# A mixture-of-experts kernel: the order of its first units, and one transpose of the mixing weights

### Which function is being tuned?

```python
var = jnp.mean(x * x, axis=-1, keepdims=True)
xn = rms_w * (x * jax.lax.rsqrt(var + EPS))
gate = xn @ wg_W + wg_b + (genre_embed @ gg_W + gg_b)
gate_w = jax.nn.softmax(gate, axis=-1)
topk_w, topk_i = jax.lax.top_k(gate_w, TOP_K)
cw = jnp.sum(jax.nn.one_hot(topk_i, E) * topk_w[..., None], axis=-2)
h1 = jax.nn.relu(jnp.einsum('bsh,ehm->bsem', x, W1) + b1)     # 128 -> 256
h2 = jax.nn.relu(jnp.einsum('bsem,emn->bsen', h1, W2) + b2)   # 256 -> 256
out_e = jnp.einsum('bsen,enh->bseh', h2, W3) + b3             # 256 -> 128
cond = jnp.einsum('bseh,bse->bsh', out_e, cw)
out = x + (fp8_gemm(bf16(cond), kernel) + bias)
```

### What does the change do?

There are four edits and a shorter warm-up. The first half of x is transposed into two banks (two tiles in each), and split in two pieces; the second half's transposes move behind unit 0's layer 1. In unit 0, the four matmuls that need only the high part of x come first, then the transpose of the biases, then the two with the low part. The transposes that bring the logits back to tokens move from before unit 0's layer 2 into it, between its matmuls with the high part of h1 and those with the low part. The mixing weights are kept as [token, expert, tile], so that one transpose of 128 x 64 takes the place of eight of 128 x 8, and one copy that of two; on VectorE, `h2_low(0)` moves ahead of the last steps of the mixing weights. The warm-up has 5 matmuls instead of 6.

```diff
-WARM_UP = 6
+WARM_UP = 5
...
-        cw = sb("cw", [P, T, E], F32)
-        cwT = sb("cwT", [E, T * P], F32)
+        cw = sb("cw", [P, E, T], F32)
+        cwT = sb("cwT", [E * T, P], F32)
...
+        X0_PARTS = ((0, HT // 2, misc[0]), (HT // 2, HT, z2[1]))
...
-            sp.wait_ge(cwT_ready, 2)
-            sp.dma_start(cw_rows, cwT[:, :]).then_inc(cw_rows_stored, 16)
+            sp.wait_ge(cwT_ready, 1)
+            sp.dma_start(cw_rows.rearrange("e (t q) -> (e t) q", q=P), cwT[:, :]).then_inc(cw_rows_stored, 16)
...
             high_part(0, 0)
-            for h in range(2):
-                act.wait_ge(xT_ready, h + 1)
-                act.activation(x_hi[:, h, :], misc[h][:, :], ACT.Copy).then_inc(x_hi_ready, 1)
+            for i, (t0, t1, bank_of) in enumerate(X0_PARTS):
+                act.wait_ge(xT_ready, i + 1)
+                act.activation(x_hi[:, 0, t0 * P:t1 * P], bank_of[:, 0:(t1 - t0) * P], ACT.Copy).then_inc(x_hi_ready, 1)
+            act.wait_ge(xT_ready, 3)
+            act.activation(x_hi[:, 1, :], misc[1][:, :], ACT.Copy).then_inc(x_hi_ready, 1)
             high_part(1, 0)
...
-            x_low(0)
+            for i, (t0, t1, bank_of) in enumerate(X0_PARTS):
+                x_low(0, t0 * P, t1 * P, bank_of, i + 1)
...
-            x_low(1)
+            x_low(1, 0, N, misc[1], 3)
...
             choose(rest, second, chosen2)
+            h2_low(0)
             link(dve.tensor_tensor(chosen1[:, :, :], chosen1[:, :, :], chosen2[:, :, :], ALU.add))
             dve.wait_ge(prob_ready, 1)
             link(dve.reduce_sum(prob_sum[:, :], prob[:, :, :], AX.X))
-            dve.tensor_tensor(cw[:, :, :], prob[:, :, :], chosen1[:, :, :], ALU.mult)
+            dve.tensor_tensor(chosen1[:, :, :], prob[:, :, :], chosen1[:, :, :], ALU.mult)
             link(dve.reciprocal(prob_inv[:, :], prob_sum[:, :]))
-            dve.tensor_tensor(cw[:, :, :], cw[:, :, :], per_token(prob_inv), ALU.mult).then_inc(cw_ready, 1)
-
-            h2_low(0)
+            dve.tensor_tensor(cw[:, :, :].rearrange("p e t -> p t e"), chosen1[:, :, :], per_token(prob_inv), ALU.mult)\
+                .then_inc(cw_ready, 1)
+
             h1_low(2)
-            for h in range(2):
-                dve.wait_ge(cwT_ps, h + 1)
-                dve.tensor_copy(cwT[:, h * N:(h + 1) * N], misc[h][0:E, :]).then_inc(cwT_ready, 1)
+            dve.wait_ge(cwT_ps, 1)
+            dve.tensor_copy(cwT[:, :], misc[0][0:E * T, 0:P]).then_inc(cwT_ready, 1)
             h2_low(1)
...
-            def early_layer2(s):
+            def early_layer2(s, between=None):
...
+                if between is not None:
+                    between()
                 pe.wait_ge(h1_lo_ready, s + 1)
...
-            transpose_x(0)
-            transpose_x(1)
+            pe.wait_ge(x_loaded[0], 16)
+            for part_of in X0_PARTS:
+                transpose_x(*part_of)
+
+
+            pe.wait_ge(w_lo_ready[0], 1)
+            pe.wait_ge(x_hi_ready, 2)
+            for m in range(MT):
+                hi, lo = (w[0][:, 0, 0, m * P:(m + 1) * P] for w in (w_hi, w_lo))
+                pe.matmul(z1[m][:, :], hi, x_hi[:, 0, :], start=True, stop=False)
+                pe.matmul(z1[m][:, :], lo, x_hi[:, 0, :], start=False, stop=False)
             pe.wait_ge(bias_loaded, 48)
             pe.transpose(z2[0][:, 0:NB + E], bias_rows[:, :], ident[0:NB + E, 0:NB + E]).then_inc(bias_cols_ps, 1)
-            pe.wait_ge(x_hi_ready, 1)
-            layer1(0)
-
-            pe.wait_ge(wg_split, 1)
-            pe.wait_ge(x_hi_ready, 2)
-            for h in range(2):
+            pe.wait_ge(x_lo_ready, 2)
+            for m in range(MT):
+                hi = w_hi[0][:, 0, 0, m * P:(m + 1) * P]
+                pe.matmul(z1[m][:, :], hi, x_lo[:, 0, :], start=False, stop=True).then_inc(z1_ready, 1)
+
+            pe.wait_ge(x_loaded[1], 16)
+            transpose_x(HT, T, misc[1])
+
+            def gate(h):
...
+            pe.wait_ge(wg_split, 1)
+            gate(0)
+            pe.wait_ge(x_hi_ready, 3)
+            pe.wait_ge(x_lo_ready, 3)
+            gate(1)
             layer1(1)
...
+            def token_logits():
+                pe.wait_ge(genre_lhs_ready, 2)
+                pe.matmul(misc[1][:, 0:E], genre_lhs[:, :], genre_rhs[:, :], start=True, stop=True).then_inc(gate_bias_ps, 1)
+                pe.wait_ge(logitsT_ready, 2)
+                for c in range(T):
+                    last = pe.transpose(misc[0][:, c * E:(c + 1) * E], logitsT[0:E, c * P:(c + 1) * P], ident[0:E, 0:E])
+                last.then_inc(logits_ps, 1)
+
             pe.wait_ge(bias_cols_ready, 1)
-            early_layer2(0)
+            early_layer2(0, token_logits)
             layer1(2)
             early_layer2(1)
...
                     pe.wait_ge(cw_ready, 1)
-                    for h in range(2):
-                        for c in range(HT):
-                            last = pe.transpose(misc[h][0:E, c * P:(c + 1) * P], cw[:, h * HT + c, :], ident[:, :])
-                        last.then_inc(cwT_ps, 1)
+                    pe.transpose(misc[0][0:E * T, 0:P], cw[:, :, :].rearrange("p e t -> p (e t)"), ident[:, :])\
+                        .then_inc(cwT_ps, 1)
                 layer2(s)
```

More of the change, by code:

```diff
@@ L484, in per_token, with x_low @@
                 return v[:, :].unsqueeze(2).to_broadcast([P, T, E])
-            def x_low(h):
-                dve.wait_ge(x_hi_ready, h + 1)
-                dve.tensor_tensor(x_lo[:, h, :], misc[h][:, :], x_hi[:, h, :].bitcast(F32), ALU.subtract)\
+            def x_low(h, c0, c1, of, n):
+                dve.wait_ge(x_hi_ready, n)
+                dve.tensor_tensor(x_lo[:, h, c0:c1], of[:, 0:c1 - c0], x_hi[:, h, c0:c1].bitcast(F32), ALU.subtract)\
                     .then_inc(x_lo_ready, 1)
@@ L700, in _, with transpose_x @@
                 pe.matmul(z1[1][:, :], warm[:, 0:P], warm[:, :], start=True, stop=True)
-            def transpose_x(h):
-                pe.wait_ge(x_loaded[h], 16)
-                for c in range(HT):
-                    last = pe.transpose(misc[h][:, c * P:(c + 1) * P], x_tok[:, h * HT + c, :], ident[:, :])
+            def transpose_x(t0, t1, to):
+                for t in range(t0, t1):
+                    last = pe.transpose(to[:, (t - t0) * P:(t - t0 + 1) * P], x_tok[:, t, :], ident[:, :])
                 last.then_inc(xT_ready, 1)
@@ L716, in layer1 @@
                     pe.matmul(z1[m][:, :], lo, x_hi[:, h, :], start=False, stop=False)
-                    if s < 2:
-                        pe.wait_ge(x_lo_ready, h + 1)
                     pe.matmul(z1[m][:, :], hi, x_lo[:, h, :], start=False, stop=True).then_inc(z1_ready, 1)
@@ L782, in _ @@
                 pe.matmul(to, wg_hi[:, :], x_lo[:, h, :], start=False, stop=True).then_inc(logitsT_ps, 1)
-            layer1(1)
[L786 to L791, removed]
+            pe.wait_ge(wg_split, 1)
[3 more added lines that the diff above has]
+            gate(1)
+            layer1(1)
+            def token_logits():
[5 more added lines that the diff above has]
+                last.then_inc(logits_ps, 1)
             pe.wait_ge(bias_cols_ready, 1)
-            early_layer2(0)
+            early_layer2(0, token_logits)
             layer1(2)
@@ L802, in _ @@
                     pe.wait_ge(cw_ready, 1)
-                    for h in range(2):
-                        for c in range(HT):
-                            last = pe.transpose(misc[h][0:E, c * P:(c + 1) * P], cw[:, h * HT + c, :], ident[:, :])
-                        last.then_inc(cwT_ps, 1)
+                    pe.transpose(misc[0][0:E * T, 0:P], cw[:, :, :].rearrange("p e t -> p (e t)"), ident[:, :])\
+                        .then_inc(cwT_ps, 1)
                 layer2(s)
                 if s == 3:
-                    pe.wait_ge(cwT_ready, 2)
+                    pe.wait_ge(cwT_ready, 1)
                 if s - 1 < U - 1:
```

### What did one profiled run look like?

One profiled execution on the slowest core, in us unless ns is written; L12 is line 12 of the kernel. 1 busy time (PEld: TensorE's weight loads), 2 busy tenths in 40 slices (PEclk: granted clock), 3 DMA queues, 4 the chain that ended last, 5 costly groups with the idle time before them and its releaser, 6 DMA issues.

```text
span 114.2 us, 1429 instructions
## 1 busy us (share of the span) xinstructions
PE 100.8 (88%) x439; PEld 77.7 (68%) x439; DVE 88.0 (77%) x130; ACT 83.9 (73%) x115; POOL 64.5 (56%) x86
## 2 busy tenths in 40 slices
PE   5899999799999999999999999999999999672130
PEld 2567886588888888888888888888888888422020
DVE  1499999794444669999787999986768667699961
ACT  4369699957978888888888888888888882561630
POOL 7749349998889999830755297624070000046280
PEclk9999999999999999999999999999999999997555
DMA  3568202314980028362030394000000000000005
GB/s 115 128 195 231 99 0 64 119 18 149 334 298 3 3 95 259 108 212 69 0 92 0 129 290 178 0 0 0 0 6 0 0 0 0 0 0 0 0 0 184
DMA packets 8471, 9.64 MB, mean 84 GB/s; under 512 B 1633, under 2 KB 7049, under 8 KB 8465
## 3 DMA queue, kind: packets, MB, share of 16 engines
q1 hardware_dynamic: 8336, 9.56, 26.2%
q0 software_dynamic: 128, 0.00, 0.1%
HBM read 9.01 MB, written 0.56 MB: 84 GB/s over the span
## 4 chain that ended last, share of the span: by engine, by line
PE 67%; DVE 22%; ACT 5%; issue 4%; DVEq 0%; ACTq 0%
PE z L732 11%; PE z L731 11%; PE z L730 11%; PE z L715 5%; PE z L716 5%; PE z L719 5%; PE y L762 3%; PE y L764 3%; PE y L763 3%; PE misc L762 2%; PE misc L764 2%; PE misc L763 2%; PE z L700 2%; DVE h_lo L494 2%; DVE x_tok L693 2%
## 5 line engine op out<-in xcount | busy, mean ns | idle before, releaser
L319 POOL TENSOR_TENSOR w_lo<-w_raw,w_hi 128x256 fp32r<-128x256 f32 (+1 forms) x23 | 28.5, 1243 | 6.7 <-ACT w_hi L395 5.1
L500 DVE TENSOR_TENSOR h_lo<-h,h_hi 128x1024 fp32r<-128x1024 f32 x15 | 22.0, 1464 | 9.2 <-ACT h_hi L418 9.1
L494 DVE TENSOR_TENSOR h_lo<-h,h_hi 128x1024 fp32r<-128x1024 f32 x16 | 21.5, 1345 | 7.1 <-ACT h_hi L405 7.1
L329 POOL CAST w_hi<-w_raw 128x256 fp32r<-128x256 f32 (+1 forms) x19 | 16.8, 883 | 18.0 <-PE misc L764 7.2
L412 ACT ACTIVATE h<-z,bias_cols 128x512 f32<-128x512 f32 x30 | 20.2, 680 | 7.7 <-PE z L732 7.0
L402 ACT ACTIVATE h<-z,bias_cols 128x512 f32<-128x512 f32 x32 | 20.8, 686 | 4.5 <-PE z L719 4.5
L732 PE MATMUL z<-h_lo,w_hi 128*128 128x512 f32 x56 | 22.3, 398 | 0.0
L731 PE MATMUL z<-h_hi,w_lo 128*128 128x512 f32 x56 | 22.2, 397 | 0.0
L730 PE MATMUL z<-h_hi,w_hi 128*128 128x512 f32 x56 | 22.2, 396 | 0.0
L405 ACT ACTIVATE h_hi<-h 128x1024 fp32r<-128x1024 f32 x16 | 17.0, 1062 | 0.5
L418 ACT ACTIVATE h_hi<-h 128x1024 fp32r<-128x1024 f32 x15 | 15.9, 1061 | 0.4
(11 more groups left out here) (145 smaller groups left out, 158.4 us busy)
## 6 DMA issues: line engine op xcount, KB each, us to landing
cw_bc<-cw_rows SPq DMA_DIRECT2D x8, 512.0 KB, 5.4
w_raw<-in_L_cond_W_dram SPq DMA_DIRECT2D x16, 128.0 KB, 3.1
w_raw<-in_L_cond_W_dram SPq DMA_DIRECT2D x8, 256.0 KB, 2.9
x_tok<-in_x_dram SPq DMA_DIRECT2D x2, 256.0 KB, 3.0
out_dram<-x_tok SPq DMA_DIRECT2D x1, 256.0 KB, 2.0
out_dram<-x_tok SPq DMA_DIRECT2D x2, 128.0 KB, 2.0
bias_rows<-in_L_cond_b_dram SPq DMA_DIRECT2D x2, 8.0 KB
k_raw<-in_L_ffn_kernel_dram SPq DMA_DIRECT2D x1, 32.0 KB, 3.0
```

The lines of the kernel that those rows point to most:

```text
L319: pool.tensor_tensor(w_lo[l][:, e % 2, :, :], w_raw[l][:, e % 2, :, :], w_hi[l][:, e % 2, :, :].bitcast(F32), ALU.subtract).then_inc(w_lo_ ...
L494: dve.tensor_tensor(h1_lo[:, slot, :, :], h1[:, slot, :, :], h1_hi[:, slot, :, :].bitcast(F32), ALU.subtract).then_inc(h1_lo_ready, 1)
L500: dve.tensor_tensor(h2_lo[:, slot, :, :], h2[:, slot, :, :], h2_hi[:, slot, :, :].bitcast(F32), ALU.subtract).then_inc(h2_lo_ready, 1)
```

### How fast was the old version?

| | |
|---|---|
| time, median of 3 | 116.2 us (116.02 to 116.24) |
| profiled execution, its own time | 115.98 us |
| its span in the trace | 114.2 us |
| TensorE matmul (PE) busy | 100.8 us, 88% |
| VectorE (DVE) busy | 88.0 us, 77% |
| ScalarE (ACT) busy | 83.9 us, 73% |
| GpSimd (POOL) busy | 64.5 us, 56% |
| chain that ended last | PE 67%, DVE 22%, ACT 5% |
| one ReLU of layer 1, mean of 32 | 686 ns |
| one high copy of h1 (L405), mean of 16 | 1062 ns |
| one low part of h1 (L494), mean of 16 | 1345 ns |

### Did it help?

The kernel now needs 1.5% more time.

The changed kernel took 118.9 us as the median of four executions (117.81 to 120.05), against 116.21 us (116.02 to 116.24) before; the executions of the changed kernel fall into two groups about 2 us apart, and it is compared with the kernel before by the lower one, where the ratio is 1.015 (95% interval 1.0126 to 1.0175). The profiled execution took 117.81 us, with a span of 116.0 us against 114.2: 1.8 us slower.

What follows compares the result with a forecast made beforehand. TensorE runs almost gapless from the third unit's first layer-2 product at 23.19 us, so its start counts. With logits 2.55 us later and about 10 us behind them, it was taken 0.4 us later: 116.6 us, range 115.4 to 117.4.

Steps and rivals of the forecast that it cites:

- The direction and the mechanism: Third unit's layer 2: late logits and the routing behind them start it 0.4 us later; slower given 0.52.
- The gain at the head: Layer 1's first product: starts near 5.45 us instead of 6.00, without four transposes and the biases ahead, 0.55 us gained.
- The delay of the logits: VectorE after unit 0's layer 2: reaches the logits at 14.35 us instead of 11.80, 2.55 us later.
- the length of the routing: VectorE from the logits on: routing, both low parts and the weights take about 10 us, as in the old trace.
- the choice within it: Third unit's low part: ready between 23.2 and 24.4 us; layer 2's start taken as 0.4 us later.
- a stretched operation might shrink: VectorE's routing: one tie operation takes 1.38 us, its neighbours 0.23, so 1.1 us of the chain is stretch.
- the upper end of 1.2: Third unit's layer 2: starts up to 1.2 us later than 23.19.
- One transpose for eight: TensorE's mixing weights: eight transposes of 0.87 us become one of about 0.15.
- a matter of a wait: Head of the kernel: a warm-up matmul less only lets the first transposes wait for the weights' copy.

Runs made afterwards that it cites:

- two kernels that differ from it only further on: Changed kernel with the logits' transposes put back ahead of unit 0's layer 2, 118.66 us; changed kernel with `h2_low(0)` put back behind the mixing weights, 121.95 us.
- the filling: Two more warm-up matmuls in TensorE's idle stretch: changed kernel 118.27 us, changed with logits' transposes put back 117.04, kernel before 116.37.

### Why was the prediction wrong?

The main cause of the 1.8 us is that VectorE gets the logits late. In the changed kernel their transposes stand behind eight matmuls of unit 0's layer 2; VectorE, idle for 0.67 and 0.49 us in front of them, starts the routing at 13.97 us instead of 11.80, and the third unit's layer 2 starts at 24.73 instead of 22.95. With two more warm-up matmuls in each kernel, put into TensorE's idle stretch at the head to make them more alike there, the changed kernel took 118.27 us, the same with only the logits' transposes put back 117.04, and the kernel before 116.37: 1.23 of 1.90 us are that one move. In the profiled executions of the first two, the head of the kernel still lost 0.65 and 0.94 us to slow first products; with these taken out, the move is 1.19 of 1.74 us. The other 0.55 us belong to the rest of the change, which was not divided further.

- **The direction and the mechanism were right.** The prediction said that the logits would reach VectorE late and that the routing would then hold up the third unit's layer 2, for 116.6 us and a range up to 117.4. The lowest two executions took 117.81 and 118.01, outside the range.
- **The gain at the head was real, and larger.** Layer 1's first product was put 0.55 us earlier; it came 1.15 us earlier (4.85 instead of 6.00). It did not last: TensorE then waited 0.81 us for the second half's low part, and VectorE's copies of the transposed logits started at 10.17 instead of 9.33.
- **The delay of the logits was, if anything, put too high.** 2.55 us were forecast, 2.17 measured: 0.84 from those copies, which follow the deferred second half of x (its low part started at 7.97 instead of 6.86), and 1.33 more from the transposes' new place. In both kernels with only the logits put back, VectorE had them at 12.64 us once the loss at the head is taken out, which is the 11.80 of before and 0.84.
- **The step that failed is the length of the routing, and the choice within it.** The prediction took about 10 us from the logits to the end of the third unit's low part, allowed that a stretched operation might shrink, got 23.2 to 24.4 us for that end, and then took a start only 0.4 us later than before. The chain took 10.66 us (13.97 to 24.63) against 10.41 before (11.80 to 22.21), so on the whole nothing shrank, and the start came 1.78 us later, beyond even the upper end of 1.2. The prediction also counted from 23.19, the start of that product in the chain, where the timeline has 22.95, which hid 0.24 us. In the kernel before, the low part was ready 0.74 us ahead of its use at 22.95. The terms add up: logits 2.17 us later, a chain 0.25 longer, 0.10 from its end to the product, less the 0.74 of slack, are the 1.78.
- **Why it did not shrink.** The late routing still met the same splits of weights on GpSimd, because they moved too, by 1.23 us: the two that stood beside one tie operation of 1.37 us started at 17.02 instead of 15.79. Two tie operations now took 1.32 and 0.67 us, and the low part of h2 1.64. With GpSimd's splits of four weight blocks cut to 8 columns the ties took 0.24 and 0.23 and the low part 1.22, but the last step of the mixing weights, now beside the next uncut split, took 1.27 us, and the chain still 9.70. The Trainium skill, "SBUF — State Buffer", section "Who interferes with whom", says that a VectorE instruction with two SBUF inputs contends with a GpSimd instruction that reads SBUF; by the same page's section "Summary: rules for kernel authors" the second one to issue is then blocked until the first finishes. The traces agree both ways. In the changed kernel the ties, with two inputs in SBUF, were stretched, while a reduction, with one, took 0.22 us beside a GpSimd split (22.16 us, the split from 22.12 to 22.86). With the splits cut, a GpSimd operation of 16 columns that started at 18.88, 0.10 us after a low part on VectorE, lasted 1.20 us, to about that one's end at 20.00; another of the same size took 0.22.
- **One transpose for eight gained nothing here.** The prediction put eight transposes of 0.87 us down to 0.15. The one took 0.30 us instead of 1.03 in the timeline, but TensorE then stood 0.82 us until the third unit's low part was there. This is read from the trace; the transpose was not tried alone.
- **The new place of the low part of h2 is not a cause of the loss.** With it put back behind the mixing weights and the rest of the change kept, TensorE waited 3.12 us instead of 1.40 at layer 3 of unit 0. The move softens what the late logits cost: in the kernel before, without it, moving the logits' transposes alone made that wait 3.10 us instead of 0.76, and the lowest executions lie 2.2 us apart (118.46 against 116.26).
- **What the prediction left out.** It priced the shorter warm-up as a matter of a wait. In the trace of the changed kernel TensorE stands idle for 0.57 us in front of layer 1, as it does in two kernels that differ from it only further on; in those two, layer 1's first products started 0.43 us apart instead of 0.23, and the second half's low part came 2.06 and 2.14 us later. Which of the shorter warm-up, the idle stretch and the input's arrival decides on it is not shown. The 1.8 us hold without it, as the trace they are read from has its products 0.23 us apart.

### What carries over to other kernels?

Moving small matmuls into a later group can let the engine that runs them go on earlier (with that move alone in the kernel before, layer 2 of unit 0 started at 10.53 us instead of 11.27), but the engine that waits for their result may begin a long chain: count from that consumer's start to the end of its chain, not from the producer. Of a late start only the slack at the chain's end is saved, here 0.74 of 2.17 us. A stretched row in an old trace should be carried over at its old length until something is found that removes its neighbour on the other engine.

### What did the hardware show that was not expected?

- The granted clock read 1.00 over the first 10 us of every trace, and yet layer 1's first 512-column products were 0.23 us apart in some and 0.43 in others (512 columns in 0.43 us are 1.2 per ns, in 0.23 us 2.2 per ns, which by estimate puts them near the two levels of 1.2 and 2.4 GHz). The warm-up matmuls themselves were 0.43 us apart. With two more of them in the idle stretch ahead of layer 1 of the changed kernel, the spacing came down to 0.23 us from 6.05 us on, and in the same kernel with the logits' transposes put back from about 7.1; in the two slow traces without the filling it stayed at 0.43 past 7 us.
- In the kernel before with the logits' transposes moved alone, TensorE waited 3.1 us amid the work, until 23.25 us. The granted clock, 1.00 until 24 us, was then 0.69 and 0.50 over the next two stretches of 2 us, 0.95 in the third and 1.00 from 30 us on, though TensorE was busy throughout from 24 us.
